# A graph attention layer on one core: the setup reordered, with four table stagings and the node tables made behind the branch

## The diff under test

1. *Table staging.* `stg` has four parts instead of two (`STG`), so block b waits for the store of block b - 4.
2. *SP's order in the setup.* The load of the edge table moves from the head of the queue to behind the fourth table store; the stores of keys and masks move from behind block 6 to behind block 12; the early queries' stores stand behind blocks 15, 18, 21 and 24.
3. *Early queries.* Made at blocks 11 to 21 instead of 7 to 17, and split into a tile with a part for each of the four, so that none waits for the store of the one before. `eqb` now lies in the ring; POOL waits for their stores at its quad 10, and the general path waits for them at its head.
4. *Edge rows.* The host also sends the sorted targets and types in the order of `relk` (a table of 800 KB instead of 400 KB), and `relk` is written densely.
5. *DVE's order.* `reln`, `pen` and `sel` go from the setup to the head of the fast path, counted by `late_set`; POOL waits for it at its quad 3, PE before its first use of `sel`. `pen` is made by one comparison with a row of 0 to 4 (`io5`) over 128 x 3 x 264 x 5 elements, a small one for the last column, and one scaling. The constants and the clearing of `aggT` go the other way, from the fast path into the setup, between the third and the fourth early query.
6. *x and the output bias.* x is loaded in five pieces of 320 KB at steps 4, 8, 12, 16 and 20 of the fast path. DVE adds the output bias to each piece six steps after its load, `project` loses its second matmul, and the scale's offset becomes `beb2`, the offset less the bias.

```diff
-COUNT = 20
+COUNT = 18
+STG = 4
-EARLY = ((7, 8), (10, 11), (13, 14), (16, 17))
+EARLY = ((11, 12), (14, 15), (17, 18), (20, 21))
+PUT_Q = (15, 18, 21, 24)
+X_IN = {4: 0, 8: 1, 12: 2, 16: 3, 20: 4}
+X_ADD = {s + 6: k for s, k in X_IN.items()}
...
-        stg = early.take([2, R, 2 * C])
+        stg = early.take([STG, R, 2 * C])
...
         def sync_setup(e):
-            e.dma_start(est.rearrange("p k t -> p (k t)"), edges).then_inc(edges_in, 16)
...
-                            stg[:, b % 2, :, :].rearrange("p r c -> p (r c)")).then_inc(kv_stored[b % 2], 16)
-                if b == 6:
+                            stg[:, b % STG, :, :].rearrange("p r c -> p (r c)")).then_inc(kv_stored[b % STG], 16)
+                if b == 3:
+                    e.dma_start(est.rearrange("p k t -> p (k t)"), edges).then_inc(edges_in, 16)
+                if b == 12:
...
-            e.dma_start(xs.rearrange("p b c -> p (b c)"), x_b).then_inc(xb_in, 16)
...
         def scalar_setup(e):
-                if b >= 2:
-                    e.wait_ge(kv_stored[b % 2], 16 * (b // 2))
+                if b >= STG:
+                    e.wait_ge(kv_stored[b % STG], 16 * (b // STG))
...
-            for r in range(R):
-                e.tensor_scalar(pen[:, 0:NW, :, :, r].rearrange("p i j g -> p g (i j)"),
-                                est[:, 2, 0:4 * G * STREAM].rearrange("p (g t) -> p g t", g=G), float(r), FAR,
-                                ALU.not_equal, ALU.mult).then_inc(vset, 1)
...
-                if n:
-                    e.wait_ge(qf_stored[n - 1], 16)
-                e.tensor_copy(eqb[:, :, 0, :], eqs[:, :, :]).then_inc(vset, 1)
+                e.tensor_copy(eqb[:, n, :, 0, :], eqs[:, :, :]).then_inc(vset, 1)
...
         def vector_fast(e):
+            e.tensor_tensor(pen[:, 0:NW, :, :, :].rearrange("p i j g r -> p g (i j) r"),
+                            est[:, 2, 0:4 * G * STREAM].rearrange("p (g t) -> p g t", g=G)[:, :, :, None].broadcast_to(
+                                [128, G, 4 * STREAM, R]),
+                            io5[:, None, None, :].broadcast_to([128, G, 4 * STREAM, R]), ALU.not_equal).then_inc(late_set, 1)
...
+            e.tensor_scalar(pen[:, :, :, :, :], pen[:, :, :, :, :], FAR, None, ALU.mult).then_inc(late_set, 1)
+            e.wait_ge(late_set, 6)
...
+                if s in X_ADD:
+                    k = X_ADD[s]
+                    e.wait_ge(xb_in[k], 16)
+                    e.tensor_tensor(xs[:, 5 * k:5 * k + 5, :], xs[:, 5 * k:5 * k + 5, :],
+                                    bob[:, None, :].broadcast_to([128, 5, C]), ALU.add).then_inc(x_ready, 1)
...
         def gpsimd_fast(e):
-                    e.wait_ge(kv_stored[0], 16 * 13)
-                    e.wait_ge(kv_stored[1], 16 * 12)
+                    table_stored(e)
+                if m == 3:
+                    e.wait_ge(late_set, 6)
+                if m == 10:
+                    queries_stored(e)
...
             def project(d, to):
-                e.matmul(to, aggT[:, b * 128:(b + 1) * 128], woT[:, :], start=True, stop=False)
-                e.matmul(to, one[0:1, 0:1].broadcast_to([1, 128]), bob[0:1, :], start=False,
-                         stop=True).then_inc(projected, 1)
+                e.matmul(to, aggT[:, b * 128:(b + 1) * 128], woT[:, :], start=True, stop=True).then_inc(projected, 1)
```

More of the change, by code:

```diff
@@ L134 @@
     ("fd", 1), ("same", 1), ("differ", 1), ("reset", 1), ("reld", 1), ("relm", 1), ("pad", 1), ("relk", 1),
-    ("wqs", 1), ("negb", 1), ("n0f", 1), ("n0m", 3), ("kbm", 1), ("kvi", 1), ("keyf", 1), ("reln", 1),
-    ("pen0", 1), ("pen", 2 * R), ("sel", 1),
+    ("wqs", 1), ("negb", 1), ("n0f", 1), ("n0m", 3), ("kbm", 1), ("kvi", 1), ("keyf", 1),
     ("v1", 1), ("v2", 1), ("v3", 1), ("v3r", 1), ("v6", 1), ("v7", 1), ("v67", 1),
@@ L140 @@
     ("eq0 2", 1), ("eb 2", 1), ("eh 2", 1), ("er 2", 1), ("em 2", 1), ("el 2", 1),
[1 row of a table removed]
-    ("tot", 1), ("tot1", 1), ("totr", 1), ("flag", 1)])
+    ("tot", 1), ("tot1", 1), ("totr", 1),
+    ("npid", 1), ("one", 1), ("eps", 1), ("tiny", 1), ("LW", 1), ("LX", 1), ("clamp", 1), ("aggT", 1), ("beb2", 1),
+    ("eq0 3", 1), ("eb 3", 1), ("eh 3", 1), ("er 3", 1), ("em 3", 1), ("el 3", 1), ("flag", 1)])
 def steps_of(bound):
@@ L350, in build @@
         fd = temp.take([2, MROW + 1], F32, HQ)
-        natt = temp.take([2, 512], I32, HQ)
+        natp = temp.take([2, 2, 512], I32, HQ)
+        keep = temp.off
         reld = temp.take([2, 512], F32, HQ)
@@ L359, in build @@
         viol = temp.take([4], F32, HQ)
-        v196 = temp.take([2, NQ])
-        lims = temp.take([2, NQ])
+        spare = Region(hb.rearrange("p m c -> p (m c)"))
+        v196 = spare.take([2, NQ])
+        lims = spare.take([2, NQ])
         tot = temp.take([8])
         ones = temp.take([1])
-        eqs = temp.take([R, C])
-        eqr = temp.take([R, C])
+        eqb = temp.take([len(FIRST_Q), R, 3, C], BF16)
+        assert temp.off <= (KR - 1) * 8 * C + 8 * C
+        late = Region(ring[:, :])
+        late.off = keep
+        eqs = late.take([R, C])
+        eqr = late.take([R, C])
+        assert late.off <= keep + 4 * 512
         room = Region(ring[:, :])
@@ L398, in build @@
         cg = room.take([C])
+        stq = room.take([2, R, QW])
         room = Region(pool[:, :])
@@ L574, in sync_setup @@
                                     mask[:, c, :, :].rearrange("p k e -> p (k e)")).then_inc(mt_stored, 16)
[L575 to L576 removed]
+                for n, at in enumerate(PUT_Q):
+                    if b == at:
                         e.wait_ge(vset, VSET[f"el {n}"])
@@ L679, in sync_fast @@
                 e.wait_ge(tq_stored[n % 2], 16 * (n // 2 + 1))
+            for k in range(len(X_IN)):
+                e.wait_ge(xb_in[k], 16)
         def sync(e):
@@ L881, in vector_setup, with early_queries @@
             e.tensor_reduce(tot[0:1, 4:5], v196[0:1, :, :], AX.XY, ALU.add).then_inc(vset, 1)
-            for n in range(len(FIRST_Q)):
+            def early_queries(n):
                 e.wait_ge(q_lift, n + 1)
@@ L903, in vector_setup @@
             e.tensor_reduce(tot[0:1, 5:6], tot[0:1, 0:5], AX.X, ALU.add).then_inc(vset, 1)
-            e.wait_ge(vset, VSET["totr"])
+            e.wait_ge(pset, PSET["pid"])
+            e.tensor_scalar(npid[:, :], pid[:, :], -1.0, None, ALU.mult).then_inc(vset, 1)
+            e.memset(one[:, :], 1.0).then_inc(vset, 1)
+            e.memset(epst[:, :], EPS).then_inc(vset, 1)
+            e.memset(tiny[:, :], 1e-12).then_inc(vset, 1)
+            e.memset(LW[:, :, :, :, :], 0.0).then_inc(vset, 1)
+            e.memset(LX[:, :, :, :], 0.0).then_inc(vset, 1)
+            e.wait_ge(clamp_in, G * 16)
+            e.tensor_scalar(clamp[:, :], clamp[:, :], -1.0, NEG, ALU.mult, ALU.add).then_inc(vset, 1)
+            e.memset(aggT[:, :], 0.0).then_inc(vset, 1)
+            e.wait_ge(small_in, 2 * 16)
+            e.tensor_tensor(beb2[:, :], beb[:, :], bob[:, :], ALU.subtract).then_inc(vset, 1)
+            early_queries(3)
             e.tensor_scalar(flag[:, :], tot[0:1, 5:6], 0.0, None, ALU.is_gt).then_inc(vset, 1)
@@ L1037, in vector_fast @@
-            e.wait_ge(clamp_in, G * 16)
-            e.tensor_scalar(clamp[:, :], clamp[:, :], -1.0, NEG, ALU.mult, ALU.add).then_inc(fast_set, 1)
-            e.memset(aggT[:, :], 0.0).then_inc(fast_set, 1)
-            e.wait_ge(fast_set, 8)
-            e.wait_ge(small_in, 2 * 16)
-            for n in range(len(FIRST_Q)):
-                e.wait_ge(qf_stored[n], 16)
+            e.tensor_tensor(reln[:, :].rearrange("p (q j) -> p q j", j=4),
+                            est[:, 0, 0:NT].rearrange("p (q j) -> p q j", j=4),
+                            n0f[:, 0:NQ, None].broadcast_to([128, NQ, 4]), ALU.subtract).then_inc(late_set, 1)
@@ new lines, in vector_fast @@
+            e.tensor_tensor(pen[:, NW, :, 0:2, :].rearrange("p j g r -> p g j r"),
+                            est[:, 2, 4 * STREAM:12 * STREAM].rearrange("p (g t) -> p g t", g=2)[:, :, 0:4, None].broadcast_to(
+                                [128, 2, 4, R]),
+                            io5[:, None, None, :].broadcast_to([128, 2, 4, R]), ALU.not_equal).then_inc(late_set, 1)
+            e.tensor_reduce(sel[:, :, :], ident[0:GH, 0:GH].rearrange("p (g r h) -> p g h r", g=G, r=R), AX.X,
+                            ALU.add).then_inc(late_set, 1)
```

114 lines of the change are left out of this document (56 added, 58 removed), and 1 row of the table VSET.

## The computation

```python
for r in range(R):
    mask = edge_types == r
    q = einsum('eh,khd->ekd', x[dst], W_Q[r])
    k = einsum('eh,khd->ekd', x[src], W_K[r])
    v = einsum('eh,khd->ekd', x[src], W_V[r])
    logits = (q * k).sum(-1) / 4 + attn_bias[r]
    attn = softmax of logits over the edges of type r that share a target
    out += segment_sum(attn * v, dst)
out = out @ out_proj_w.T + out_proj_b
y = layernorm(out + x) * ln_gamma + ln_beta
result = layernorm(x + y)
```

## Where the time went without the edit

| | before |
|---|---|
| three runs, us | 1213.93, 1207.82, 1216.61 (median 1213.93) |
| profiled execution, us | 1210.28 |
| its span, us | 1208.6 |
| busy: PE, DVE, ACT, POOL | 938.7, 1004.7, 488.5, 812.9 us |
| mean granted TensorE clock | 0.555 |

### Profiler output for the unedited kernel

The page is one execution under the profiler, slowest core; times in us unless marked ns, Lnnn a source line. Parts: engine busy times, 40 slices in busy tenths (PEclk is TensorE's granted clock), DMA queues, the critical chain, the costliest instruction groups (busy, mean ns, idle before and its releaser), DMA issues.

```text
span 1208.6 us, 18779 instructions
## 1 busy us (share of the span) xinstructions
PE 938.7 (78%) x5226; PEld 826.5 (68%) x5226; DVE 1004.7 (83%) x1835; ACT 488.5 (40%) x849; POOL 812.9 (67%) x843
## 2 busy tenths in 40 slices
PE   6693477888788888787887987888878777887685
PEld 3352367877687777766886876787768677776674
DVE  6841688888887898889888998888889998889985
ACT  3353434434344434444444444444434243334311
POOL 0006777777777777777777777777777777777600
PEclk8896655555555555555565555556555555555555
DMA  7578655655655656556565556655665565555500
GB/s 279 192 305 254 181 175 172 177 178 181 182 178 158 185 174 186 176 158 193 179 190 174 154 171 187 183 174 164 188 168 171 145 176 163 166 163 151 148 0 12
DMA packets 120365, 208.83 MB, mean 173 GB/s; under 512 B 22733, under 2 KB 79434, under 8 KB 120002
## 3 DMA queue, kind: packets, MB, share of 16 engines
q0 software_dynamic: 37632, 102.81, 29.1%
q1 hardware_dynamic: 81618, 102.53, 27.4%
q10 hardware_dynamic: 1008, 2.25, 0.6%
HBM read 176.51 MB, written 30.99 MB: 172 GB/s over the span
## 4 chain that ended last, share of the span: by engine, by line
POOL 41%; issue 21%; DVE 16%; PE 11%; DMA 6%; ACT 2%; DVEq 1%; SPq 0%; POOLq 0%; ACTq 0%
POOL ring L1290 41%; PE pp L1423 4%; PE pp L1383 3%; DMA ring<-KVtab,kvi 3%; DVE pool L1178 2%; DVE av L1149 2%; PE pp L500 2%; DVE pen L861 1%; DVE Tt L1085 1%; DMA KVtab<-pool 1%; DVE Mt L1191 1%; DMA qwin<-Qfast 1%; DVE pool L1094 1%; DVE pool L1215 1%; ACT pool L739 1%
## 5 line engine op out<-in xcount | busy, mean ns | idle before, releaser
L1290 POOL DMA_INDIRECT ring<-KVtab,kvi x784 | 810.3, 1033 | 331.2 <-issue 229.7
L1423 PE MATMUL pp<-ohn,av 128*128 128x32 f32 x1568 | 355.2, 391 | 69.4 <-DVE aggT L1059 68.1
L1383 PE MATMUL pp<-qwin,pool 128*128 128x128 bf16 x2352 | 279.2, 306 | 164.1 <-ACT pool L744 84.5
L1423 PEld LDWEIGHTS pp<-ohn,av 128*128 128x128 f32 x1568 | 345.0, 324 | 89.5 <-DVE aggT L1059 87.7
L1383 PEld LDWEIGHTS pp<-qwin,pool 128*128 128x128 bf16 x2352 | 245.0, 146 | 209.7 <-ACT pool L744 118.0
L1094 DVE TENSOR_TENSOR pool<-pp,ring 128x512 f32<-128x512 f32 x196 | 133.5, 681 | 128.4 <-issue 76.6
L762 ACT ACTIVATE Et<-pool 120x512 f32<-120x512 f32 (+1 forms) x66 | 41.6, 631 | 271.4 <-DVE pool L1074 271.4
L739 ACT ACTIVATE pool<-rkb,npid 128x512 bf16<-128x512 bf16 x196 | 138.6, 707 | 15.0 <-DMA rkb<-Ktab 14.7
L744 ACT ACTIVATE pool<-pool,one 128x512 bf16<-128x512 bf16 x196 | 141.4, 722 | 6.4
L1414 PEld LDWEIGHTS pp<-sel,pool 120*128 120x128 f32 (+1 forms) x536 | 130.9, 326 | 8.7 <-issue 6.9
L1149 DVE TENSOR_TENSOR av<-ring,pp 128x512 f32<-128x512 f32 x198 | 133.6, 678 | 0.0
(11 more groups left out here) (110 smaller groups left out, 746.1 us busy)
## 6 DMA issues: line engine op xcount, KB each, us to landing
rkb<-Ktab SPq DMA_DIRECT2D x196, 128.0 KB
mk<-Mtab SPq DMA_DIRECT2D x201, 100.2 KB
qwin<-Qfast SPq DMA_DIRECT2D x196, 96.0 KB, 3.9
KVtab<-pool SPq DMA_DIRECT2D x25, 640.0 KB, 3.6
ring<-KVtab,kvi POOLq DMA_INDIRECT x784
Qfast<-pool SPq DMA_DIRECT2D x25, 480.0 KB, 3.2
xs<-in_x_b SPq DMA_DIRECT2D x1, 1600.0 KB, 8.3
out<-hb SPq DMA_DIRECT2D x24, 64.0 KB, 2.7
```

The source lines that it names most:

```text
L1290: e.indirect_dma_start(kv[:, home(m), j, :], None, KV, bass.IndirectOffsetOnAxis(kvi[:, 4 * q + j:4 * q + j + 1], 0)).then_inc(kv_in[m % 6 ...
L1383: last = e.matmul(pp[2 + m % 2][:, j * C:(j + 1) * C], ohr[:, m % OR, j * C:(j + 1) * C], qwin[:, m % 2, k * C:(k + 1) * C], start=(k == 0 ...
L1423: last = e.matmul(to, av[:, f % AR, j * C:(j + 1) * C], ohn[:, f % AR, j, :], start=(j == 0), stop=(j == 3))
```

## A guess before measuring

POOL, issuing gathers without a wait for 1048.8 us, bounds the kernel, with 63.6 behind. From the profiled 1210.28: -22.9 + 5.4 + 1 + 0.5 - 3.6 = 1190.7, forecast 1190 us, range 1182 to 1203.

## Measured

Faster: a run takes 1.5% less time than it did.

The changed kernel takes **1193.29 us**, median of 4 runs (1192.4 to 1196.22), against 1211.66, median of 4 of the kernel before (1207.82 to 1216.61): a ratio of 0.985, 95% interval 0.9806 to 0.9894. Forecast were 1190 (1182 to 1203). The profiled execution takes 1192.66 us, 1190.9 of them span; before it was 1210.28 and 1208.6.

What follows compares the result with a forecast made beforehand.

Steps and rivals of the forecast that it cites:

- The start: Setup: PE at 2.16 us a block, fewer halts, so the first gather starts at 73.3, 22.9 us earlier.
- -3.0 and +1.0 us, so 19.4: Setup, first store's landing: edge table moved back -3.0, natural-order tables 400 KB larger +1.0, so 19.4 instead of 21.38.
- The first gather's hold: Head of the fast path: DVE writing `pen` with two SBUF inputs holds POOL's first gather to 79.65, +5.4 us.
- one lone and four dense writes: DVE's single `pen` instruction: each group of five costs 9.2 ns, 7.3 us in all, between bounds of 4.6 and 17.9.
- The second gather: Head of the fast path: the scaling behind `pen` may hold the second gather 0 to 4.7 us; taken as +1.
- The bias: Projections: the second matmul goes, hidden in the main loop but five times in the last 45 us, -3.6 us.
- x: Fast path: five bias additions to x can each hold one gather, 0 to 3 us; taken as +0.5.
- signs of being right: Expected profile: ACT's store waits near 0 from block 4, first gather near 73, `pen` 5 to 9 us, gathers 1049.
- (1): First gather: POOL isn't held, as `pen` is written at the dense rate or earlier; 1184 us, chance 0.17.
- (2): First gather: `pen` at the lone rate ends at 89.5 and holds it by 16.0; 1201 us, chance 0.13.
- (3): Setup: stores bound by the transfer at 299 GB/s, gathers start at 83.6, past `pen`; 1194.6 us, chance 0.12.
- (4): Setup: PE's clock falls to 0.50, a block costs 2.17 us more; all 23 give 1234 us, chance 0.04.

Runs made afterwards that it cites:

- Experiment 11: Changed kernel with the edge table's load back at the head of SP's queue, ahead of the table stores: 1196.97 us, ratio 0.9861 to the kernel before.
- experiment 1: Changed kernel with two stagings again instead of four: 1205.99 us, ratio 0.9934 to the kernel before.
- experiment 2: Changed kernel with the node tables made as before, in the setup behind the edge tables: 1207.65 us, ratio 0.9954 to the kernel before.
- experiment 5: Changed kernel with the node tables in dense form moved into the setup, input-check steps between early queries: 1193.20 us, ratio 0.9827 to the kernel before.
- experiment 6: As experiment 5, with constants, accumulator clearing and bias difference also ahead of DVE's wait for the edge table: 1186.14 us, ratio 0.9779 to the kernel before.
- experiment 10: The kernel of experiment 5 run once more, unchanged: 1191.33 us, ratio 0.9826 to the kernel before.
- experiment 12: Changed kernel with `pen` made by its old one-input instructions, at the head of the fast path: 1191.32 us, one run.
- experiment 7: Kernel of experiment 5 plus six one-input bf16 scalings of `pen` at the head of the fast path: 1189.96 us, one run.
- experiment 8: Kernel of experiment 5 plus three two-input f32 additions of the accumulator at the head of the fast path: 1195.09 us, one run.
- experiment 3: Changed kernel with the output bias added by the second matmul again, the additions to x removed: 1196.06 us, ratio 0.9854 to the kernel before.
- experiment 9: The changed kernel run once more, unchanged: 1195.21 us, ratio 0.9858 to the kernel before.

## Review

### Why the prediction was right

**The start: forecast 22.9 us earlier, measured 19.9.** The way was right: PE at 2.16 us a block between its halts, a halt at the fourth query behind the clearing (2.2 forecast, 1.63 measured), gathers bound by the last store. The term that was mis-sized is the first store's landing, "-3.0 and +1.0 us, so 19.4": ACT packed behind it at 22.21, later than the 21.38 before, and "no halt" became 1.29 us. Block 2 itself began 0.6 later than before (12.85 against 12.26), the last store took 4.25 instead of 3.6.

The rate of 413 GB/s that I took isn't the reason. At the 253 of 6 to 14 us the same bytes would give -4.9 and +1.6, an earlier store still. Experiment 11 parts the two terms. With the edge table at the head, as before, ACT packs at 25.32; in the twelve profiles that have it behind the fourth store, at 21.88 to 23.30. So the move brought 2.0 to 3.4 us, near the 3.0 of the forecast. But 25.32 is 3.9 later than 21.38, and of the loads ahead only the table in natural order has grown. Its 400 KB, put at +1.0, go with 3.9. The stagings don't explain it: with two of them, in experiment 1, ACT packs at 22.56. Why these bytes cost so much stays open.

For DVE the larger table gained nothing by then. `relk` before, written in steps of 128 elements, and now, behind the wait for the table:

```profile
16.88 4.71 DVE L835 TENSOR_TENSOR pool<-ring 100x1024 bf16<-100x1024 f32 x1
```

```profile
17.04 1.23 DVE L853 TENSOR_TENSOR ring<-ring 100x1024 f32<-100x1024 int32 x1 [2.12 <-DMA ring<-in_natural]
...
20.16 1.23 DVE L859 TENSOR_TENSOR pool<-ring 100x1024 bf16<-100x1024 f32 x1
```

The dense form saves 3.5 us, but DVE gets to `kvi` at 22.8 in both kernels, and now waits there for the edge table until 29.66. No run undoes this part alone, so what it is worth in the total isn't shown.

**The first gather's hold: forecast +5.4, measured +3.86.** Place and cause were right (it is gone in experiments 2, 5, 6, 10 and 12). Two sizes were not. `pen` took 4.51 us, 1.14 ns an element, where I took 7.3 for "one lone and four dense writes": close to my lower bound of 4.6. By the Trainium skill (Advanced Engine Details and Errata, SBUF Cachelines), whose rule I set against my value, these groups run at full speed; the trace agrees, with 4.51 us against 4.6 at the dense rate. And DVE came later: 5.54 us from the flag's row to `reln`, against 4.2 before; why isn't shown. The gather ended 0.12 behind the scaling, not 0.75 behind `pen`, as it did behind the scalings in experiment 7.

**The second gather: forecast +1, measured 0.** The scaling's hold fell on the first gather instead. That it holds at all, which I had left open from 0 to 4.7, experiment 7 shows. The Trainium skill (SBUF — State Buffer, Who interferes with whom) names both kinds, two SBUF inputs and the 2-port modes; experiments 7, 8 and 12 agree on which instructions hold, as far as the fast scaling is such a mode, which no trace records. By that section of the Trainium skill issue order decides who blocks; here a gather that was issued ahead of an addition is held too (below).

**The bias: forecast -3.6, measured -4.26** behind the last gather, and +4.6 when put back. The five chain rows of 0.72 to 0.74 were the right ones; what came over them in the chain I did not follow further.

**x: forecast +0.5.** The five gathers beside the additions lost 0.7 us in all. One addition with its gather:

```profile
160.43 1.16 POOL L1330 DMA_INDIRECT ring<-KVtab,kvi  x1 [0.30 <-issue]
```

```profile
160.83 0.82 DVE L1099 TENSOR_TENSOR xs<-xs,small 128x640 f32<-128x640 f32 x1
```

**What I had left out: 1.9 of the 2.6 us more in the stretch.** The prediction took the stretch for fixed at 1048.8. Over the fourteen profiles of the table it lies between 1046.3 and 1057.1, and one kernel alone gave 1057.1 and 1049.5 (experiments 5 and 10), so 2.6 are within what the same loop gives by chance. But the two kernels without the additions, before and experiment 3, have 1047.4 and 1048.4, and of the twelve with them only experiment 2 has less. That no lasting part is in the 2.6 isn't shown.

**The sum.** 1190.7 against the 1192.66 of the profile is 2.0 off. The terms miss by +3.0 (start), -1.5 (first gather), -1.0 (second), +0.2 (x), +1.9 (left out) and -0.7 (end). That the sum came so close is in part luck: misses of both signs cancel. Two of the signs of being right failed as well: `pen` took less than the 5 to 9 us, and ACT's wait for stores was 8.7 us, not near 0.

**The rivals.** (1): `pen` was written at the dense rate, but POOL was held all the same; not so in experiments 5 and 6. (2), the lone rate, is false. (3), stores bound by the transfer at 299 GB/s, is false: the first gather came at 76.27, not 83.6, and 410 GB/s moved from 24 to 28. (4), the clock, is false for this profile (1.00 to 72 us), but experiment 9 shows its small form, in which one block was slow.

### What to carry to other kernels

Two halts in one pipeline need not add: here either repair without the other showed some 2 us and both 16, and a part of that was a load which the same change had moved back. Try such repairs together before one is dropped. A larger load can cost more than its bytes at the best rate: here 400 KB went with 3.9 us, not 1.0. Beside an engine that issues gathers, ask of each neighbour's instruction whether it holds them, not how long it takes; and put work that nobody waits for where its engine waits for a load.

### What the runs showed of the hardware

- **Scans on DVE hold gathers.** Counted from the timelines of the changed kernel: of 784 gathers 198 start inside a scan with both inputs in SBUF. 104 of these take over 1.15 us, and all 198 together take 65.2 us more than 0.95 each. Of 71 that start in a scan with an input in PSUM none takes over 1.15. Over the profiles these holds add up to 61.7 us (experiment 2, stretch 1046.3) to 73.3 (experiment 5, stretch 1057.1): the spread of the stretch is mostly that of these holds. Some 60 us of POOL's time lie there still.
- **A gather that is already running is held too.** Three of the five beside the additions to x started 0.40 to 0.44 us ahead of one and ended 0.06 before its end, after 1.16 to 1.20 us. The other two started 0.06 and 0.16 ahead and took 0.95 and 0.96.
- **One input can hold, and a slow instruction need not:** the scaling at 0.3 ns an element does, the old `pen` at 4.5 ns an element doesn't (experiments 7 and 12).
- **Spacing of the written elements goes with DVE's rate.** bf16 results took 1.2 ns an element dense (`relk` now) and 1.14 in groups of five (`pen` now), but 4.5 one by one 30 bytes apart (`pen` before) and 4.6 in steps of 128 elements (`relk` before).
